# A routed feed-forward kernel with cross attention: weight splits moved, dummy products, a tile table in two parts

## The diff under test

Weight pieces of the first product are split at other points: two more before the groups' loop, five a group after that, most of VectorE's before the placing of the group's rows. The second expert weights get memory of their own beside the first phase's buffers and are loaded and split from group 2 on. TensorE gets 20 dummy fp16 products of 512 columns at the start and 10 after the scores of group 1. The table is made, turned and copied in an early part (48 tiles), which alone is waited for before the loop, and a late part, turned and copied in the loop's fifth tile. The inner size of the shared expert is padded from 352 to 384 with zeros, and the mask's bias is added by one product for a group instead of four. Constants come in two loads and without unused columns; some buffers lie elsewhere.

```diff
-Q2_ORDER = (2, 0, 1, 3)
 SI = 352
 SC = -(-SI // P)
+SIP = SC * P
...
+K_TRI, K_K128, K_ID1, K_PAD, K_END = (c - (P - E) for c in (C_TRI, C_K128, C_ID1, C_PAD, C_END))
 PIECES = E
+WARM, WARM_AGAIN = 20, 10
...
+        sb("spacer", [P, 832])
+        W1s = sb("W1s", [P, KC, 2 * SIP])
+        W2s = sb("W2s", [P, SC, D])
+        hid_s = sb("hid_s", [P, SC, GT])
+        over = ExitStack()
+        raw2 = allocator(over)("raw2", [P, E, IC, D])
+        over.close()
+        W2l = sb("W2l", [P, E, IC, D], f32r)
+        wide = sb("wide", [P, E * T + G * E])
...
-        table_ps = bank[0:1, 2, :].rearrange("p (q n) -> p q n", q=4)
+        table_ps = [bank[0:1, 2, 0:2 * P].rearrange("p (q n) -> p q n", q=2),
+                    bank[0:1, 6, 2 * P:4 * P].rearrange("p (q n) -> p q n", q=2)]
+        warm_ps = bank[:, 6, :]
...
-            def load_second():
-
-                sp.wait_ge(readout_done, NGRP)
-                for h in range(2):
...
+            def load_second(h):
+                to, of = raw2[:, 8 * h:8 * h + 8, :, :], w2[:, 8 * h:8 * h + 8, :]
+                for dst, src in ((to[0:IR, :, 0, :], of[:, :, 0:D]), (to[IR:KA, :, 0, :], of[0:KA - IR, :, D:2 * D]),
+                                 (to[0:KB, :, 1, :], of[KA - IR:IR, :, D:2 * D]),
+                                 (to[KB:2 * KB, :, 1, :], of[KA - IR:IR, :, D:2 * D])):
+                    sp.dma_start(dst, src).then_inc(raw2_in[h], 16)
...
-            for dst, src in ((const[:, :], consts), (mask_words[:, :, :], mask), (selector[:, :], sel),
+            for dst, src in ((const[:, 0:K_TRI], consts[:, 0:K_TRI]), (const[:, K_TRI:K_END], consts[:, C_TRI:C_END]),
+                             (mask_words[:, :, :], mask), (selector[:, :], sel),
                              (gates_in[:, :], gates), (gate_w_in[:, :, :], gate_w)):
...
-            sp.dma_start(W1s[:, :, :], w1s).then_inc(w1s_in, 16)
+            sp.dma_start(W1s[:, :, :].rearrange("p c (q n) -> p c q n", q=2)[:, :, :, 0:SI],
+                         w1s.rearrange("p c (q n) -> p c q n", q=2)).then_inc(w1s_in, 16)
...
-            for m in range(4, 6):
+            for m in range(4, 8):
                 load_piece(m)
             store_x2(0)
...
-            for m in range(6, 10):
+            for m in range(9, 12):
                 load_piece(m)
             load_ctx(2)
             store_x2(1)
             load_x(3)
-            load_piece(10)
-            load_piece(11)
+            load_piece(12)
+            load_piece(13)
             store_shared(0, 0)
             store_shared(0, 1)
             load_ctxT(3)
-            load_piece(12)
-            load_piece(13)
+            load_piece(14)
+            load_piece(15)
             load_ctx(3)
             store_x2(2)
-            load_piece(14)
-            load_piece(15)
+            load_second(0)
             store_shared(1, 0)
             store_shared(1, 1)
-            load_second()
+            load_second(1)
             store_x2(3)
...
+                sp.wait_ge(table_read, 2)
...
-                for t in range(G):
-                    nc.tensor.matmul(score_ps[:, t, :], selector_r[:, :], bias[:, g * G + t, :],
-                                     start=True, stop=False)
+                nc.tensor.matmul(score_ps, selector_r[:, :], bias[:, g * G:(g + 1) * G, :], start=True, stop=False)
+                for t in range(G):
                     for c in range(KC):
                         end = nc.tensor.matmul(score_ps[:, t, :], xnT[:, t, c, :], ctxT_in[:, t, c, :],
-                                               start=False, stop=c == KC - 1)
+                                               start=False, stop=t == G - 1 and c == KC - 1)
                 end.then_inc(scored, 1)
...
-                r = srows(c)
-                for dst, at in [((gate_ps[c % 2], 0), (up_ps[c % 2], SI))[q] for q in parts]:
+                for dst, at in [((gate_ps[c % 2], 0), (up_ps[c % 2], SIP))[q] for q in parts]:
                     for k in range(KC):
-                        a = slice(at + c * P, at + c * P + r)
+                        a = slice(at + c * P, at + (c + 1) * P)
                         tok = slice(k * GT, (k + 1) * GT)
-                        end = nc.tensor.matmul(dst[0:r, :], W1s[:, k, a], x2T[g % 2][:, tok],
+                        end = nc.tensor.matmul(dst, W1s[:, k, a], x2T[g % 2][:, tok],
                                                start=k == 0, stop=k == KC - 1)
...
+            warm = hid_s[:, 0, :].bitcast(f16)
+
+            def keep_warm(times):
+
+                for _ in range(times):
+                    nc.tensor.matmul(warm_ps, warm[:, 0:P], warm[:, 0:512], start=True, stop=True)
+
+            pe.wait_ge(warm_made, 1)
+            keep_warm(WARM)
+            pe.wait_ge(consts_in, 16 * 6)
             transpose_xn(0)
...
             scores(1)
+            keep_warm(WARM_AGAIN)
             pe.wait_ge(valid_made, 1)
...
+            def turn_table(late):
+
+                pe.wait_ge(table_made, late + 1)
+                for q in range(2):
+                    at = 4 + 2 * late + q
+                    end = nc.tensor.matmul(table_ps[late][:, q, :], tile_of[:, at:at + 1], identity, start=True, stop=True)
+                end.then_inc(table_turned, 1)
+
             shared_up(n, 0)
             rank(n)
             shared_up(n, 1)
+            turn_table(0)
             shared_up(n, 2)
-            pe.wait_ge(table_made, 1)
-            for q in range(4):
-                end = nc.tensor.matmul(table_ps[:, q, :], tile_of[:, 4 + q:5 + q], identity, start=True, stop=True)
-            end.then_inc(table_turned, 1)
...
-                if static and j == 0:
-                    pe.wait_ge(s_out_made, 2 * NGRP)
+                if static and j == 1:
+                    pe.wait_ge(s_out_made, 2 * NGRP - 1)
...
-                if static and j == 1:
+                if static and j == 2:
                     pe.wait_ge(low2_made, E // Q2)
+                    pe.wait_ge(s_out_made, 2 * NGRP)
...
+                    if static and j == 4:
+                        turn_table(1)
...
+            def read_table(late):
+                act.wait_ge(table_turned, late + 1)
+                a, b = (EARLY, SW) if late else (0, EARLY)
+                nc.scalar.copy(tile_table[:, :, a:b], table_ps[late][:, :, 0:b - a]).then_inc(table_read, 1)
...
+            high(2)
+            high(3)
             for n in range(NGRP - 1):
                 if n > 0:
                     copy_xnT(n + 1)
                 shared_tanh(n, 0)
-                for m in range(2 + 4 * n, 6 + 4 * n):
-                    high(m)
+                high(5 * n + 4)
+                high(5 * n + 5)
                 exp_scores(n + 1)
                 shared_tanh(n, 1)
                 copy_probsT(n + 1)
+                if n + 2 < NGRP:
+                    for m in range(5 * n + 6, 5 * n + 9):
+                        high(m)
+                else:
+                    high2(0)
                 shared_tanh(n, 2)
                 norm_x2(n + 1)
                 copy_x2T(n + 1)
                 exp_logits(n + 1)
                 if n + 2 < NGRP:
                     norm_x(n + 2)
+                else:
+                    high2(1)
                 shared_out(n, 0)
                 shared_out(n, 1)
             n = NGRP - 1
             shared_tanh(n, 0)
-            high(14)
-            high(15)
+            act.wait_ge(x2_stored, 16 * NGRP)
+            high2(2)
             shared_tanh(n, 1)
-            high2(0)
+            read_table(0)
             shared_tanh(n, 2)
-            act.wait_ge(x2_stored, 16 * NGRP)
-            high2(1)
-            act.wait_ge(table_turned, 1)
-            nc.scalar.copy(tile_table[:, :, 0:EARLY], table_ps[:, 0:2, 0:EARLY])
-            nc.scalar.copy(tile_table[:, :, EARLY:SW], table_ps[:, 2:4, 0:SW - EARLY]).then_inc(table_read, 1)
-            high2(2)
+            high2(3)
             shared_out(n, 0)
             shared_out(n, 1)
-            high2(3)
...
+                        read_table(1)
...
+            nc.vector.memset(hid_s[:, 0, :], 0.0).then_inc(warm_made, 1)
...
+            nc.vector.memset(W1s[:, :, :].rearrange("p c (q n) -> p c q n", q=2)[:, :, :, SI:SIP], 0.0)
...
             for n in range(NGRP - 1):
                 route(n)
-                low(4 * n + 1)
+                for m in range(5 * n + 1, 5 * n + 4):
+                    low(m)
                 place(n)
                 shared_act(n, 0)
                 score_max(n + 1)
-                for m in range(4 * n + 2, 4 * n + 5):
-                    low(m)
+                low(5 * n + 4)
+                low(5 * n + 5)
                 shared_act(n, 1)
                 attend(n + 1)
                 norm_x2(n + 1)
...
                     rstd(n + 2, 0)
                     shift_of(n + 2, 0)
             n = NGRP - 1
+            low2(0)
             route(n)
             early_table()
+            low2(1)
```

(95 more changed lines are left out.)

10 lines of the change are left out of this document (removed).

## What the kernel has to compute

```python
# layernorm(x): (x - mean) / sqrt(var + 1e-5); silu_and_mul(a): silu(first half) * second half
scores = einsum('bsd,bmd->bsm', layernorm(x), ctx) / sqrt(256)
scores = where(mask[:, None, :], scores, -1e30)
read = einsum('bsm,bmd->bsd', softmax(scores), ctx)
read = where(any(mask, axis=-1)[:, None, None], read, 0)
x = x + tanh(g_xattn[0]) * read

xf = layernorm(x).reshape(2048, 256)
shared_out = silu_and_mul(xf @ shared_w1.T) @ shared_w2.T
probs = softmax(xf @ gate_w.T)                      # 16 experts
routing_weights, selected = top_k(probs, 6)
combine = zeros((2048, 16)).at[arange(2048)[:, None], selected].add(routing_weights)
gate_up = einsum('th,eoh->teo', xf, w1)             # w1: 16 x 352 x 256
moe_out = einsum('te,tei,ehi->th', combine, silu_and_mul(gate_up), w2)
out = x + tanh(g_ffn[0]) * (moe_out + shared_out)
```

## Where the time went without the edit

| what | us |
|---|---|
| median of 3 executions | 433.46 (430.6 to 436.9) |
| profiled execution, its own time | 432.45 |
| span of the profile | 430.6 |
| TensorE busy in the span | 360.4 |
| GpSimd busy in the span | 276.2 |
| VectorE busy in the span | 308.4 |
| ScalarE busy in the span | 196.8 |
| TensorE busy from 200 to 240 us | 39.63 of 40 |
| TensorE busy from 150 to 165 us | 9.95 of 15 |
| TensorE's longest waits from 112 to 215 us | 5.0, 3.4 and 2.5 |

### One profiled run, no edit

The page is one execution under the profiler, slowest core; times in us unless marked ns, Lnnn a source line. Parts: engine busy times, 40 slices in busy tenths (PEclk is TensorE's granted clock), DMA queues, the critical chain, the costliest instruction groups (busy, mean ns, idle before and its releaser), DMA issues.

```text
span 430.6 us, 9061 instructions
## 1 busy us (share of the span) xinstructions
PE 360.4 (84%) x2147; PEld 309.2 (72%) x2148; DVE 308.4 (72%) x1002; ACT 196.8 (46%) x561; POOL 276.2 (64%) x211
## 2 busy tenths in 40 slices
PE   0859879979979659979999999999999999998000
PEld 0646466566565349979999999999999999997000
DVE  5764795695768866867788777887787787886044
ACT  1430526316313544545556566556566556664000
POOL 0000677777777897887888787777777777776300
PEclk9995988988979888999999999999999999999555
DMA  7579467774399689488888988787878878875598
GB/s 224 187 274 349 183 209 283 225 278 161 126 260 279 240 248 336 109 141 140 151 150 140 150 141 150 137 133 127 140 131 136 137 129 133 133 107 52 118 414 293
DMA packets 59913, 80.24 MB, mean 186 GB/s; under 512 B 6770, under 2 KB 51956, under 8 KB 59894
## 3 DMA queue, kind: packets, MB, share of 16 engines
q1 hardware_dynamic: 39302, 51.30, 39.3%
q0 software_dynamic: 20592, 28.72, 38.3%
HBM read 40.00 MB, written 39.99 MB: 186 GB/s over the span
## 4 chain that ended last, share of the span: by engine, by line
PE 62%; DMA 13%; SPq 8%; DVE 7%; issue 4%; POOL 2%; ACT 2%; POOLq 0%; DVEq 0%
PE bank L430 7%; PE bank L432 7%; PE bank L431 7%; PE bank L518 6%; PE bank L621 5%; DMA sum_x<-x_in 4%; PE bank L663 4%; SPq L327 3%; DMA part<-sum_z 3%; PE bank L666 3%; PE bank L667 3%; PE bank L664 3%; PE bank L665 3%; PE bank L650 2%; PE bank L651 2%
## 5 line engine op out<-in xcount | busy, mean ns | idle before, releaser
L1173 POOL DMA_INDIRECT slots<-rows,place_ids x96 | 104.9, 1093 | 74.0 <-issue 73.1
L430 PE MATMUL bank<-W1h,xTh 128*128 x222 | 82.1, 370 | 5.0 <-DVE xTl L1122 5.0
L432 PE MATMUL bank<-W1h,xTl 128*128 x222 | 72.1, 325 | 0.0
L431 PE MATMUL bank<-W1l,xTh 128*128 x222 | 71.8, 324 | 0.0
L807 ACT ACTIVATE gated<-bank 128x176 f32<-128x176 f32 x111 | 35.3, 318 | 66.3 <-PE bank L432 66.3
L1136 DVE SCALAR_TENSOR_TENSOR hidden<-gated,tokens,bank 128x176 f32<-128x176 f32 x111 | 44.1, 397 | 16.1 <-DVE gated L1133 0.3
L1133 DVE SCALAR_TENSOR_TENSOR gated<-gated,bank 128x176 f32<-128x176 f32 x111 | 37.4, 337 | 25.2 <-ACT gated L807 25.2
L1122 DVE TENSOR_TENSOR xTl<-bank,xTh 128x256 fp32r<-128x256 f32 x111 | 47.1, 425 | 6.5 <-ACT xTh L798 3.3
L430 PEld LDWEIGHTS bank<-W1h,xTh 128*128 128x128 f32 x222 | 42.2, 190 | 6.8 <-issue 5.3
L518 PE MATMUL bank<-x2T,W1s 128*128 128x512 f32 (+1 forms) x96 | 46.3, 620 | 0.0
L621 PE MATMUL bank<-const,tokens 128*128 128x128 f32 x222 | 42.9, 275 | 3.3 <-DMA tokens<-slots 2.4
(11 more groups left out here) (157 smaller groups left out, 816.2 us busy)
## 6 DMA issues: line engine op xcount, KB each, us to landing
tokens<-slots SPq DMA_DIRECT2D x111, 144.0 KB, 2.6
raw<-in_w SPq DMA_DIRECT2D x16, 352.0 KB, 5.6
slots<-pad_rows SPq DMA_DIRECT2D x17, 144.0 KB
x_in<-in_x SPq DMA_DIRECT2D x4, 512.0 KB, 6.2
ctxT_in<-in_ctx_t SPq DMA_DIRECT2D x4, 512.0 KB, 5.2
ctx_in<-in_ctx_n SPq DMA_DIRECT2D x4, 512.0 KB, 3.9
sum_x<-x_in SPq DMA_DIRECT2D x4, 512.0 KB, 3.7
sum_z<-pad_rows SPq DMA_DIRECT2D x1, 2048.0 KB
```

Source lines behind the costliest of these rows:

```text
L430: nc.tensor.matmul(dst, lh, rh, start=start, stop=False)
L431: nc.tensor.matmul(dst, lh, rl, start=False, stop=False)
L432: return nc.tensor.matmul(dst, ll, rh, start=False, stop=stop)
L1173: nc.gpsimd.indirect_dma_start(out=slots, out_offset=bass.IndirectOffsetOnAxis(ap=place_ids[:, g % 2, t, r:r + 1], axis=0), in_=rows[g % 2 ...
```

## Forecast, written ahead of the run

Three chains bound the first phase, TensorE the loop; the last dispatch limits the gain: opening 7 us, less 2.4 for a split, plus up to 8.5 from long dispatches, taken as 12: 433.5 - 12 = 421.5 us, range 414 to 429.

## On the chip

The kernel now needs 0.51% less time.

The changed kernel takes 431.27 us (median of 20 executions, 429.34 to 434.19) against 434.55 us of the kernel before in the same runs (430.6 to 436.9). The medians lie 3.3 us apart; the ratio, by which the text goes, is 0.9949, 95% interval 0.9926 to 0.9972: about 2.2 us faster, where 12 us were forecast. The profiled execution took 430.71 us, its span is 428.9 us (before: 432.45 and 430.6).

The account below looks back on a forecast made before the run.

Parts of the forecast that it names:

- the limit of the gain: GpSimd's dispatch queue before the loop: tile 12 needs the first scatter, issued after the last dispatch, so 12 us are gained.
- ScalarE's wait for the store of x2: Before the loop: ScalarE waits until 147.4 us for this store, queued behind the second weights; loading those from group 2 avoids it.
- TensorE's waits of 5.0 and 3.4 us behind the weight splits: In the first phase: TensorE was to lose both of these waits.
- the loop started 10 us earlier: Start of the tile loop: claimed some 16 us earlier, a gain that could not all be kept.
- The opening: Start of the first phase: dummy products keep TensorE's clock up; places of group 0 and all dispatches about 7 us earlier.
- the fast durations: TensorE's opening at full clock: transposes 1, scores 2 to 3, logits and transposes of x2 1.5, shared products 2 us.
- 2.4 us for a split: Ahead of the placing: a weight split now standing there takes 2.4 us off the last dispatch's gain.
- The long dispatches: GpSimd's dispatches of 7.75 and 2.72 us shrink to 0.97 with less weight traffic beside them: up to 8.5 us.
- The table: ScalarE's reading of the tile table before the loop: near 133 us, where it was copied at 149.3 us.

## Looking back

### Why the prediction was wrong

**The main cause.** GpSimd's 96 dispatches, the indirect DMAs that write token rows into the experts' slots, are one unbroken queue from the places of group 0 (the slot numbers of its rows) to the first scatter, the accumulating DMA of the loop's first tile. Tile 12 of the loop needs that scatter, as it reuses the first tile's buffer. The queue began at 45.2 instead of 45.5 us and took 131.5 instead of 134.2 us, so the load of tile 12 came 3.0 us earlier. The 9.8 us by which the loop was ahead at tile 10 became a wait of 9.1 us for tile 12's rows. The time follows that first scatter: over the kernel before, the changed one and its four variants that keep the order of the queue, it came at 176.7 to 180.4 us in the traces, and the rest of the execution took 252.8 to 254.0 us in each. With half of the last group's dispatches put among the first twelve scatters that wait went, and the kernel took 427.99 us, a ratio to the kernel before of 0.9858 instead of 0.9949: 4 us less, where 5 to 9 were expected. With the same edit in both kernels the change was worth 8.5 us by the ratios instead of 2.2 (436.29 and 427.99 us).

**What held.** The prediction named this queue and the first scatter as the limit of the gain. ScalarE's wait for the store of x2 went, TensorE's waits of 5.0 and 3.4 us behind the weight splits shrank to 0.5 and 1.3, and the loop started 10 us earlier (16 were forecast).

**The opening, forecast at 7 us: the step that failed first.** Places of group 0 came 0.3 us earlier. The forecast took the fast durations for every product of the opening, and took each product's gain for a gain of the whole chain. After the first dummies only the first transposes were fast (1.06 us for 1.94). With the single bias product they brought the end of group 0's scores forward by 2.8 us, but VectorE was reducing the mask until 18.9 us, took the maxima only 0.4 us earlier than before, and the readout (the product of probabilities and context) started at 23.2 us in both kernels. From 20 to 32 us the granted clock was then 0.50, and the readout took 3.78 us for 1.99. In the kernel before, the same stretch had 0.97. The second dummies did help: the ranks were ready at 40.8 instead of about 43.1 us. But three splits, 2.49 us, now stand ahead of the first placing, where one of 0.89 us had been hidden in the wait for the ranks, and the placing began at 42.93 us. The forecast took off 2.4 us for a split, which is the length of one of the second weights; it stands ahead of the placing of the last group, where it cost nothing: the queue runs behind these places (those of group 3 are made at 136.8 us, while group 2's last dispatch is issued at 142.06). Of the placings the first alone counts, and there the splits were left out of the sum.

**The long dispatches, forecast at up to 8.5 us.** Two dispatches of 7.75 and 2.72 us were to shrink to 0.97 us, with less traffic of weight loads beside them. The second weights' loads moved earlier and the dispatch of 7.75 us went, but four of 1.96 to 2.84 us came in place of it and the one of 2.72, and the excess over 0.97 us fell from 8.5 to 6.4 us. The term was worth 2.1 us. What the traces show beside every one of them is VectorE splitting second expert weights. In the kernel before, six such instructions in a row ran from 148.12 to 155.01 us, and the dispatch issued at 148.10 lasted until 155.85. In the changed kernel the eight instructions run as four pairs of 2.35 us, each beside a dispatch. In all eight traces 28 dispatches take over 1.9 us, one for each such pair or row, and each ends 0.84 to 0.86 us after it. A dispatch that ran when a split began could still take its 0.97 us (140.78 to 141.75 us, with the split from 140.83). The change spread these splits and took none away from the dispatches. No run moved a split to try this.

**The table, forecast at 133 us.** It was copied at 139.3, behind an activation of the shared expert that waited for TensorE until 138.8 us, and the loads started at 147.0, as SyncE also waits until the rows of group 2 have landed (145.5 us). That wait on the same queue was missed. With the early table copied behind one more weight split, at 146.3 us, the kernel took 431.7 us (ratio 0.9939), no more than without that.

**What a long wait adds.** Behind the 9.1 us wait the granted clock of the stretch was 0.54, and two tiles took 3.7 and 3.0 instead of 2.0 us. This ate most of the 3 us at once: at the transposes of tile 15 the changed kernel was 0.4 us ahead (192.05 against 192.41). With 75 dummy products in the wait the clock stayed at 1.00 and the two tiles were fast, and in the traces 1.7 of the 2.4 us lasted to tile 60; the time, 432.03 us, doesn't resolve that. Clock loss is therefore a part of the answer, at most 2.4 of the 10 us that are missing, and not the cause.

**The part of the dummies.** Without them the kernel took 433.89 us, ratio 1.0029, slightly slower than the kernel before. The small gain of the change hangs on them. How much they give differs between executions: of five traced kernels with them, three made the places of group 0 at 42.2 to 44.0 us (42.2 with its three splits put behind) and two at 46.1 to 46.3, the value without dummies (46.2). In the two, the scores of group 1 were fast (2.05 us for 16), the second dummies ended at 31.4 us, TensorE was idle for 2.3 us, and from 33.6 to 41 us the granted clock was 0.50; in the three, the dummies ran up to the transposes of x2, and it was 1.00. The Trainium skill, on its page "TensorE: Matmul & The Clock Gate", part 1, says that the gate has two levels set by how busy the array has been, and that the same kernel can meet the change at different places in different runs. These traces agree: the same eight transposes of x2 took 1.04 to 1.07 us in three and 1.94 in two.

What stays open: what an earlier placing of group 0 is worth by itself. It was tried, by putting its three splits behind it. The first dispatch came at 43.5 us, but the dispatches took 2.2 us longer in sum, the first scatter came at 177.2, and the time of 431.96 us is not resolved from the changed kernel's. Why the readout is slow in the changed kernel, with and without dummies, is open as well.

### What to carry to other kernels

When an engine's queue has no gaps, only its first start, its length and the place of the awaited item in it count; work taken off other engines turns into a wait for that item. Its length can depend on what another engine does beside it: set the timelines of the two side by side before putting a long item down to traffic. And ask, before moving a start forward, what else the next stage waits for: here both the loads and tile 12 hung on dispatches. Reordering the queue, so that the awaited item doesn't stand behind work that is needed only later, brought more (4 us) than the whole change (2.2 us), and both ends of a reordering have to be counted: in the kernel before the same edit cost 0.5%.

### What the runs showed of the hardware

An indirect DMA of GpSimd takes 0.97 us of it and 0.30 us between two, an accumulating one 1.54 to 1.57 and 0.30. Interleaved, a pair takes 3.2 us. Beside each row of VectorE's splits of second expert weights (two inputs in SBUF, 1.2 us an instruction) one dispatch is long and ends 0.84 to 0.86 us after the row, in 28 of 28 cases; that the split holds it up wasn't tried by an edit. The Trainium skill, "Perfetto Trace Analysis", section "DMA Instruction — SWDGE (GPSIMD)", says that the end in the profile is that of making descriptors and not of the data's move. This trace agrees: the dispatch at 142.06 is listed with 1.96 us, and its rows landed 3.46 us after its start.

Taking products out of the opening didn't make what followed faster. With one bias product instead of four and no dummies, TensorE was busy 7.17 instead of 8.81 us from 10 to 20 us, and the readout at 23 us took 3.51 instead of 1.99 us. That the smaller activity is the reason is a guess, as the two kernels differ in more, and no run put the four products back.

The granted clock of the profile and the durations can disagree at the start. In the kernel before it is listed as 1.00 from 8 to 12 us, where eight transposes took 1.94 us, and from 9.5 to 11 us in the changed kernel as well, where the same eight took 1.06 us. Without the dummies it is listed as 1.00 from 20 to 27 us, with the readout at 3.51 us. There the durations tell more.
